# Weight pieces with their own semaphores, later ORs, and four identity products ahead of each attention unit

### What is the reference?

```python
# x (8, 256, 512), ctx (8, 256, 128), fp32; 32 query heads, 8 key/value heads, D = 16
def xattn(q, k, v):
    scores = einsum('bkgsd,bktd->bkgst', qh, kh) / sqrt(D)
    return einsum('bkgst,bktd->bkgsd', softmax(scores), vh)   # back to (8, 256, 512)
def ffn(x):                                                    # ternary weights, 512 -> 1408 -> 512
    g = (x @ gate_w.T) * gate_s
    u = (x @ up_w.T) * up_s
    return ((silu(g) * u) @ down_w.T) * down_s
x = x + tanh(g_xattn) * xattn(layernorm(x), ctx, ctx)
x = x + tanh(g_ffn) * ffn(layernorm(x))
```

### What does the change do?

The 16 pieces keep their size. Instead of three semaphore lanes used in turn there is one pair of semaphores for each piece, and the waits that the lanes needed are gone. The three copies and the load that stood before the attention steps are gone from there; copies and loads are now spread over the steps of batches 0 to 6, one or two of them in a step. The ORs (`gather_bits`) follow a table. PE gets four identity products ahead of the first T product of each unit but the first.

```diff
-EARLY_PIECES, PER_BATCH = 2, 2
-WPIECES = EARLY_PIECES + PER_BATCH * (B - 1)
+WPIECES, WLEAD = 16, 5
-WLANES = 3
+BRIDGE = 4
+W_ORDER = [("copy", n) for n in range(WLEAD)]
+for _n in range(WPIECES - WLEAD):
+    W_ORDER += [("load", _n), ("copy", _n + WLEAD)]
+W_ORDER += [("load", n) for n in range(WPIECES - WLEAD, WPIECES)]
+def weight_moves(b, k):
+    at = sum(2 if v % UNITS == 2 and v < 4 * UNITS else 1 for v in range(UNITS * b + k))
+    return W_ORDER[at:at + (2 if k == 2 and b < 4 else 1)] if b < B - 1 else []
+GATHERED = {(1, 2): (0,), (2, 1): (1,), (2, 2): (2,), (3, 1): (3,), (3, 2): (4,), (4, 1): (5,), (4, 2): (6,),
+            (5, 1): (7,), (5, 2): (8,), (6, 0): (9,), (6, 1): (10,), (6, 2): (11,), (6, 3): (12,), (7, 0): (13,),
+            (7, 1): (14, 15)}
...
             def load_weights(n):
-                if n >= WLANES:
-                    sp.wait_ge(w_seen, n - WLANES + 1)
-                    waited(sp, sp_passed)
-                sp.wait_ge(w_copied[n % WLANES], 16 * (n // WLANES + 1))
-                sp.dma_start(w_sb[:, piece(n)].bitcast(F32), w_dram[:, piece(n)]).then_inc(w_in[n % WLANES], 16)
+                sp.wait_ge(w_copied[n], 16)
+                sp.dma_start(w_sb[:, piece(n)].bitcast(F32), w_dram[:, piece(n)]).then_inc(w_in[n], 16)
             def copy_weights(n):
-                if n >= WLANES:
-                    sp.wait_ge(w_in[n % WLANES], 16 * (n // WLANES))
-                    waited(sp, sp_passed)
...
             load_k(0)
-            for n in range(EARLY_PIECES + 1):
-                copy_weights(n)
...
             load_q(3)
-            load_weights(0)
...
-                if not last and k < PER_BATCH:
-                    n = EARLY_PIECES + PER_BATCH * b + k
-                    if first and k == 0:
-                        load_weights(1)
-                    load_weights(n)
-                    if n + 1 < WPIECES:
-                        copy_weights(n + 1)
+                for kind, n in weight_moves(b, k):
+                    if kind == "load":
+                        load_weights(n)
+                    else:
+                        copy_weights(n)
...
-                if first and k == 1:
-                    for n in range(EARLY_PIECES):
-                        gather_bits(n)
-                if 1 <= k <= PER_BATCH and not last:
-                    gather_bits(EARLY_PIECES + PER_BATCH * b + k - 1)
+                for n in GATHERED.get((b, k), ()):
+                    gather_bits(n)
...
-                if last and k == 0:
+                if last and k == 1:
                     dve.wait_ge(w_seen, WPIECES)
...
+                if started:
+                    pe.wait_ge(exp_done, 2 * PAIRS * u - 1)
+                    keep_busy(BRIDGE)
                 shifted(b, k, 0, started)
                 shifted(b, k, 1, started)
```

More of the change, by code:

```diff
@@ L202, in build @@
         x1_stored = sem("x1_stored")
-        w_in = [sem(f"w_in{n}") for n in range(WLANES)]
-        w_copied = [sem(f"w_copied{n}") for n in range(WLANES)]
+        w_in = [sem(f"w_in{n}") for n in range(WPIECES)]
+        w_copied = [sem(f"w_copied{n}") for n in range(WPIECES)]
         w_seen = sem("w_seen")
@@ L294, in load_weights @@
             def load_weights(n):
-                if n >= WLANES:
-                    sp.wait_ge(w_seen, n - WLANES + 1)
-                    waited(sp, sp_passed)
-                sp.wait_ge(w_copied[n % WLANES], 16 * (n // WLANES + 1))
-                sp.dma_start(w_sb[:, piece(n)].bitcast(F32), w_dram[:, piece(n)]).then_inc(w_in[n % WLANES], 16)
+                sp.wait_ge(w_copied[n], 16)
+                sp.dma_start(w_sb[:, piece(n)].bitcast(F32), w_dram[:, piece(n)]).then_inc(w_in[n], 16)
             def copy_weights(n):
-                if n >= WLANES:
-                    sp.wait_ge(w_in[n % WLANES], 16 * (n // WLANES))
-                    waited(sp, sp_passed)
-                sp.dma_start(w_dram[:, piece(n)], weights[:, piece(n)]).then_inc(w_copied[n % WLANES], 16)
+                sp.dma_start(w_dram[:, piece(n)], weights[:, piece(n)]).then_inc(w_copied[n], 16)
             def store_x1(b):
@@ L670, in gather_bits @@
                 wide = at.stop - at.start
-                dve.wait_ge(w_in[n % WLANES], 16 * (n // WLANES + 1))
+                dve.wait_ge(w_in[n], 16)
                 if n:
```

### What does the profiler show before the change?

The page is one execution under the profiler, slowest core; times in us unless marked ns, Lnnn a source line. Parts: engine busy times, 40 slices in busy tenths (PEclk is TensorE's granted clock), DMA queues, the critical chain, the costliest instruction groups (busy, mean ns, idle before and its releaser), DMA issues.

```text
span 622.0 us, 8039 instructions
## 1 busy us (share of the span) xinstructions
PE 557.7 (90%) x2769; PEld 394.0 (63%) x2769; DVE 315.8 (51%) x434; ACT 243.1 (39%) x434; POOL 253.6 (41%) x317
## 2 busy tenths in 40 slices
PE   3789987997959959599599999999999999999995
PEld 2785654654635536356364468888888888888884
DVE  5677856446847657467487223325242424242223
ACT  1014773463736726447356632222222322222220
POOL 7545462362624724527045022253325342524213
PEclk9795996595977958859677699999999999999998
DMA  6767567357574483744921004000400040003001
GB/s 208 197 189 230 152 167 210 95 146 216 137 239 117 142 271 105 212 126 130 290 64 37 34 22 148 1 1 34 169 0 0 34 169 0 0 34 102 0 1 70
DMA packets 32307, 69.94 MB, mean 112 GB/s; under 512 B 3985, under 2 KB 15249, under 8 KB 29713
## 3 DMA queue, kind: packets, MB, share of 16 engines
q1 hardware_dynamic: 32272, 69.49, 37.1%
HBM read 52.18 MB, written 25.43 MB: 125 GB/s over the span
## 4 chain that ended last, share of the span: by engine, by line
PE 70%; DMA 8%; POOL 7%; DVE 6%; issue 3%; SPq 3%; ACT 2%; POOLq 0%; DVEq 0%
PE gu_ps L1133 26%; PE acc_ps L1144 13%; PE t_ps L964 9%; PE s_ps L946 8%; PE o_ps L978 8%; DMA w_sb<-w_scratch 6%; DVE negmax L648 4%; POOL keys L496 3%; SPq L274 2%; PE tr_ps L985 2%; POOL qt_parts L476 2%; PE t_ps L1008 1%; POOL keys L488 1%; PE gu_ps L994 1%; PE tr_ps L932 1%
## 5 line engine op out<-in xcount | busy, mean ns | idle before, releaser
L839 ACT ACTIVATE probs<-t_ps 128x512 f32<-128x512 f32 x256 | 149.2, 595 | 119.5 <-PE t_ps L964 113.3
L648 DVE TENSOR_REDUCE negmax<-s_ps 128x4 f32<-128x1024 f32 x128 | 152.1, 1219 | 55.4 <-PE s_ps L946 54.3
L946 PE MATMUL s_ps<-keys,q_st 65*128 65x256 f32 x512 | 102.0, 330 | 43.5 <-DVE negmax L648 39.2
L1133 PE MATMUL gu_ps<-xt_hi,w_sb 128*128 128x512 f32 x352 | 139.7, 397 | 0.4 <-DVE hid L767 0.4
L1133 PE MATMUL gu_ps<-xt_lo,w_sb 128*128 128x512 f32 x352 | 138.8, 394 | 0.0
L964 PE MATMUL t_ps<-q_st,keys 67*128 67x512 f32 x256 | 128.0, 520 | 1.3 <-ACT probs L839 0.9
L946 PEld LDWEIGHTS s_ps<-keys,q_st 65*128 65x128 f32 x512 | 91.5, 229 | 54.7 <-DVE negmax L648 41.7
L589 POOL TENSOR_TENSOR hid_lo<-hid,hid_hi 128x512 fp32r<-128x512 f32 x44 | 56.8, 1291 | 144.7 <-ACT hid_hi L900 144.7
L964 PEld LDWEIGHTS t_ps<-q_st,keys 67*128 67x128 f32 x256 | 56.1, 228 | 75.6 <-ACT probs L839 46.2
L762 DVE SCALAR_TENSOR_TENSOR silu<-th,gu_ps 128x512 f32<-128x512 f32 x44 | 30.3, 688 | 136.9 <-ACT th L892 136.9
L978 PE MATMUL o_ps<-probs,v_aug 128*32 128x512 f32 x512 | 85.6, 748 | 0.0
(11 more groups left out here) (59 smaller groups left out, 460.1 us busy)
## 6 DMA issues: line engine op xcount, KB each, us to landing
q_st<-q_parts SPq DMA_DIRECT2D x64, 256.0 KB, 4.4
w_scratch<-weights SPq DMA_DIRECT2D x16, 528.0 KB, 6.2
w_sb<-w_scratch SPq DMA_DIRECT2D x16, 528.0 KB, 5.7
q_parts<-qt_parts SPq DMA_DIRECT2D x64, 128.0 KB
x_ring<-x SPq DMA_DIRECT2D x8, 512.0 KB, 7.0
k_raw<-ctx_t SPq DMA_DIRECT2D x32, 128.0 KB, 2.8
x_scratch<-x_ring SPq DMA_DIRECT2D x8, 512.0 KB, 4.9
c_ln<-x_scratch SPq DMA_DIRECT2D x4, 1024.0 KB, 7.2
```

The source lines that it names most:

```text
L648: dve.tensor_reduce(negmax[u % 2][:, 4 * t:4 * t + 4], s_ps[t % 2][:, :, :], AX.X, ALU.max, negate=True).then_inc(max_done, 1)
L839: act.activation(probs[:, tt, i, :], t_ps[j % 2][:, :], ACT.Exp, scale=RSCALE).then_inc(exp_done, 1)
L946: mm = pe.matmul(s_ps[t % 2][:, ST * g + st, :], q_st[u % QSLOTS][0:SROWS, UG * t + g, st * P:(st + 1) * P], keys[b % 2][h][0:SROWS, kv_of ...
L1133: mm = pe.matmul(gu_ps[slot][:, half, :], as_kind(w[:, k, i * P:(i + 1) * P]), as_kind(part[:, k, :]), start=(k == 0 and part is xt_hi), s ...
```

### What were the times without the change?

| | us |
|---|---|
| median of 3 runs | 625.18 (621.7 to 637.63) |
| the profiled execution | 623.84, its span 622.0 |
| PE busy | 557.7 (90% of the span) |
| DVE, ACT, POOL busy | 315.8, 243.1, 253.6 |
| PE busy from 400 to 622 us | 214.69, at a granted clock of 0.99 |
| PE busy from 40 to 94 us | 50.53, at a granted clock of 0.87 |

### What did the forecast say?

From about 45 to 349 us the prediction took a ring of PE, DVE and ACT, not one engine, to bound the kernel. Sum: 625 - 39 - 35 - 2 + 10 + 6 = 565 us, range 535 to 598 us.

### What happened to the run time?

New time over old: 0.9424, so faster.

| | before | after |
|---|---|---|
| median, 10 runs each | 627.6 us (621.7 to 637.88) | 595.95 us (582.78 to 604.61) |
| ratio | | 0.9424, 95% interval 0.9348 to 0.95 |
| profiled execution, its span | 623.84, 622.0 | 599.23, 597.4 |
| from the first T product to the first feed-forward product | 44.6 to 360.1 = 315.5 us | 44.3 to 335.2 = 290.9 us |
| mean granted clock there | 0.77 | 0.89 |

The profiled execution of the changed kernel is one of its longer ones, so its 24.6 us of gain in the span understate the 31.6 us between the medians. All of it lies in the attention; from the first feed-forward product on both take 262 us (622.0 - 360.1 = 261.9, 597.4 - 335.2 = 262.2).

The account below looks back on a forecast made before the run.

Parts of the forecast that it names:

- The 39 us of waits: Attention: PE stood 39.2 us before its score products for DVE's late maxima; nearly all taken away, counted as 39 us.
- 35 us from a better clock: Five attention stretches: PE's 218 us busy at mean clock 0.75 would be 164 at full clock; 35 of 54 us counted.
- The cost of the identity products: Attention, PE: 31 x 4 added products, four at 0.45 us, all 14 us, partly inside existing waits; 10 us counted.
- The new waits: Attention: with PE faster, SP's in-order issue and GpSimd's key preparation should make new waits of about 6 us.
- The start-up: Before the attention: the copies leave the start-up, worth perhaps 2 us.
- The strongest way to the other side: Attention: keys, q loads and maxima placement become the next wait, clock near 0.75, products pure addition; about 629 us.

### Why was the prediction right, and where its 565 us missed?

The forecast was faster, 565 us with 535 to 598 us as the range; the kernel took 595.95 us (before: 627.6 us), a ratio of 0.9424 [0.9348, 0.95]. Direction and range hold, the central value is 31 us too low.

**The main cause of the gain.** DVE no longer ORs a weight piece that is still in flight. Its idle time before the ORs fell from 50.6 to 1.3 us, and PE's wait for the maxima, which DVE then took late, from 39.2 to 0.3 us. With the ORs two units later as the only effective change, the kernel took 606.79 us against 626.09 us (ratio 0.965 [0.9561, 0.9738]), 19.3 us of gain. With copies and loads spread as well, still without the identity products, it took 591.0 us against the same 626.09 us, another 15.8 us. Together that is about the whole gain, the first part of it the larger.

**The 39 us of waits** that the prediction took away were sized right: 38.9 us went.

**The clock.** The prediction counted 35 us from a better clock. Counted each until the next product starts, the score, T and value products took 29.4 us less (259.7 to 230.3 us) as the attention's mean clock rose from 0.77 to 0.89. The size was about right, its source only in part. The prediction tied the low clock to the waits for DVE alone. The mean clock over a whole execution was 0.874 before, 0.901 with only the ORs later (which took nearly all the waits for DVE away), 0.928 with the transfers spread as well, and 0.940 with the identity products as the only change, which left the waits for DVE in place. On a second chip the whole change had 0.933, and 0.905 without the identity products. So the waits for DVE held a part of the clock, the spread transfers gave a part, and the identity products another. That the 35 us came so near is in part luck: without the identity products, which the prediction took for pure cost, the score, T and value products took 246.5 us in the profiled execution, only 13.2 us less than before. The Trainium skill, page "TensorE: Matmul & The Clock Gate", section "HAM oscillation — how this bites in real kernels", describes a kernel whose waits for transfers throw TensorE back to its lower clock again and again. The traces here agree in kind: the granted clock falls to 0.50, the lower of its two levels, behind waits of 1.8 us for query tiles as behind waits of 7.3 us for the maxima.

**The cost of the identity products was mis-sized, the largest error.** The prediction read a chain entry "0.89 us, x8" as eight products and priced four at 0.45 us, 14 us in all, of which it counted 10. The trace has two records for each fp32 identity product (144 records for the 72 products of the kernel before), so the eight records were four products. The 124 added products took 29.3 us of PE's time: 31 x 0.89 = 27.6 us at full clock, and the rest because some groups of four ran at half clock, 1.51 us in one place.

**What those products give back.** The prediction treated them as pure addition. Added alone to the kernel before, they made it faster: 609.5 us, ratio 0.9718 [0.9653, 0.9783], with PE's wait for the maxima still at 34.7 us, but the score, T and value products 31.8 us shorter. Inside the full change they are worth nothing measurable: 599.59 us with them and 599.76 us without them on one chip (ratios 0.9485 and 0.9575, intervals overlapping). The time spent at half clock fits that difference. Of the two levels, full and half speed, an execution with mean clock c spends 2 x (1 - c) of its span at half; that is an estimate from the means of all runs. Alone, the products took it from 2 x (1 - 0.874) x 623.8 = 157 us to 2 x (1 - 0.940) x 608.4 = 73 us. Inside the full change they took it from 2 x (1 - 0.905) x 598.5 = 114 us to 2 x (1 - 0.933) x 599.7 = 80 us. So there was less to win, 34 us at half clock instead of 84, for the same 29 to 31 us of added work. That this is the reason is argued from these numbers; no run isolates it.

**The new waits were under-sized, the second error.** The prediction allowed 6 us for new waits and named SP's in-order issue and GpSimd's key preparation, which was the right place. PE's wait for query tiles rose from 3.6 to 16.1 us and its wait for the split maxima from 1.2 to 3.1 us, 14.4 us in all. SP reaches the load of a query tile late, behind stores that wait for GpSimd, and the six loads that PE waited for in the attention took 6.3 to 9.0 us on nearly full DMA engines (share 0.86 to 1.01 in windows of 12 to 13 us around them), where the median of all such loads was 4.4 us before and 4.9 us after. That SP is held at all fits the Trainium skill, page "DMA: Bandwidth & Descriptors", section "Anatomy of one DMA — SWDGE (gpsimd) path", by which a semaphore wait happens on the issuing sequencer and not in the DMA engine. The trace agrees, here for SP's queue: four stores waited 0.8 us for GpSimd's part, ready at 154.85 us, and the load behind them, which needs none of them, went out at 158.53 us. The larger part of that delay, 3.7 us, is the issuing of the four stores and two more transfers. With the weight transfers moved from the first two steps of a batch to the last two, the waits appeared there instead. They were 1.43 to 3.36 us in steps with three weight transfers and 0.3 to 0.4 us in steps with two, and the kernel took 585.3 us, against 599.59 us for the whole change on the same chip.

**The start-up** was to give 2 us. The first T product came at 44.3 instead of 44.6 us, so taking the three early copies away gave next to nothing.

**The sum again.** With the terms as measured, 29 instead of 35 us from the clock, nothing from the start-up, 29 instead of 10 us for the identity products and 14 instead of 6 us of new waits, the same sum gives 625 - 39 - 29 + 29 + 14 = 600 us; the profiled execution took 599.23 us. All four errors lean the same way, 6 + 2 + 19 + 8 = 35 us, and the range was wide enough to hold them. The strongest way to the other side, new waits in the same places, a clock near 0.75 and 629 us, came true only in the waits, and there at 14 us.

### What carries over to other kernels?

Before a wait on a hot engine is moved away, find what that engine's next input hangs on; here, with only the ORs moved, 37 us of waiting for the maxima went and 17 us of waiting for query tiles came, which all pass through the one in-order transfer queue. Filler products on PE paid here where much of the time was spent at half clock, and stopped paying where there was less of it; price them by the number of products in the source, check how many records one product has, and don't add up rows of records that overlap. With a single issuing queue, give the transfers that nobody waits for to the steps in which the dependent ones have slack.

### What did the runs show of the hardware that was not expected?

The granted clock can stay at half although the profile shows PE busy without a gap: 13.00 of 13.00 us busy in two stretches running at 0.50, after a wait of 4.53 us, with full speed back only some 40 us later. That was the kernel with only the ORs later. In the same execution a wait of 4.74 us was followed by full speed within about 7 us, so the length of the wait doesn't decide it. Nor do the identity products rule it out: with them as the only change, PE was busy 20.00 of 20.00 us at 0.51 from 48 to 68 us. But the longest stretches at half speed were shorter with them. In windows of 4 us they lasted up to 31 us in the kernel before, 48 us with only the ORs later, and 27 and 31 us in two executions with the transfers spread but no identity products. In four executions with the products the longest lasted 10 to 24 us. What ends such a stretch, these traces don't show.

Short waits matter as well: 1.62 us of waiting for a query tile at full clock was followed by a stretch at 0.60, while waits of 0.3 to 0.4 us, with the weight transfers moved to the end of a batch, left the clock at 1.00. A wait of 1.32 us was followed by 0.94 in one place (97 to 110 us) and by 0.67 in another (247 to 260 us), so here too the length of the wait alone doesn't decide.

A record of a product reaches past the start of the next one. The eight records of four fp32 identity products are shown busy for 1.06 us at full clock and delay the next product by 0.8 to 0.9 us. So the busy times of rows add up to more than PE's own: 37.1 us of added row time were 29.3 us of added work.
